# Routed experts of the last block: 128-row units with the rows stationary and the weights moving, each expert split once into a ring of three

## The diff under test

Slots are cut into 23 units of 128 rows instead of 15 tiles of 256. In `up` a unit's 128 rows stand in the array and 512 columns of w1 or w3 move, so the hidden values come out with the rows on the partitions. They are then turned by four transposes (`turn_hidden`) before `down`. Each of the eight experts is loaded and split once. The split weights stand in a ring of three; experts 0 and 1 are split by ScalarE and VectorE (one part of expert 0 by GpSimd), the other six by GpSimd alone. TensorE reads two values for every unit from SBUF into registers: the place of its expert in the ring, and how many experts must be split. The first four units are gathered by products, now of split rows, and the rows of the others are read from the scattered rows. Buffers are reused from earlier stages for rows and hidden values.

```diff
-TILE = 256
+TILE = 128
 TILES = (2 * TOK + EXPERTS * (TILE - 1)) // TILE
 SLOTS = TILES * TILE
...
+    RING = 3
+    WINDOW = 2 * TILE
+    GATHERED = 4
+    X0, T_BANK, Y_BANK = 5, 4, 7
...
-        stage = [pre.stage0, sb("stage1", [P, WC])]
-        wh = [sb(f"wh{n}", [P, WC], F32R) for n in range(2)]
-        wl = [sb(f"wl{n}", [P, WC], F32R) for n in range(2)]
-        rows = sb("rows", [P, TILES, 2, D])
-        rows_hot[1] = rows[:, 11:TILES].rearrange("p j h s -> p (j h) s")
-        xh, xl = (w[:].rearrange("p k n -> p (k n)")[:, 0:2 * KD * TILE].rearrange("p (a k t) -> p a k t", a=2, k=KD) for w in (c.wh_gated, c.wl_gated))
+        stage = [sb(f"stage{n}", [P, WC]) for n in range(2)]
+        wh = sb("wh", [P, RING * WC], F32R)
+        wl = sb("wl", [P, RING * WC], F32R)
+        rows = sb("rows", [P, TILES, D])
+        rows_hot = [w[:].rearrange("p k (a s) -> p (k a) s", s=WINDOW) for w in (c.xTh, c.xTl)]
+        last = (RING - 1) * WC
+        scratch_h, scratch_l = (w[:, last:last + NT * D].rearrange("p (t d) -> p t d", d=D) for w in (wh, wl))
+        spare_h, spare_l = (w[:].rearrange("p k n -> p (k n)") for w in (c.wh_gated, c.wl_gated))
+        xh, xl = (w[:, 0:2 * KD * TILE].rearrange("p (a k t) -> p a k t", a=2, k=KD) for w in (spare_h, spare_l))
+        hidh, hidl = (w[:, 512:512 + 2 * FF].rearrange("p (a f t) -> p a f t", a=2, f=FT) for w in (spare_h, spare_l))
         act1 = c.w_gated[:].rearrange("p k n -> p (k n)")[:, 0:1024].rearrange("p (a n) -> p a n", a=2)
-        hid = sb("hid", [P, 2, 512])
-        hidh = sb("hidh", [P, 2, FT, TILE], F32R)
-        hidl = sb("hidl", [P, 2, FT, TILE], F32R)
...
+        def turned(j):
+            return j // 2 + 1 if j < GATHERED else j - GATHERED + GATHERED // 2 + 1
+
+        def bank_rows(j, k):
+            if j == 0:
+                return ps[:, X0, k * WINDOW:(k + 1) * WINDOW].rearrange("p (a t) -> p a t", t=TILE)
+            if j < GATHERED:
+                at = k * WINDOW + j % 2 * TILE
+                return ps[:, X0 + 1, at:at + TILE].unsqueeze(1)
+            return ps[:, X0 + j % 2, k * TILE:(k + 1) * TILE].unsqueeze(1)
...
+            def load_weights(e):
+                if e == 2:
+                    sp.wait_ge(w_low, 2)
+                if e >= 2:
+                    sp.wait_ge(w_ready, e - 1)
+                sp.dma_start(stage[e % 2][:], c.dram["w_experts"][e]).then_inc(stage_in[e % 2], 16)
+
+            def load_rows(n):
+                first, last = chunks[n]
+                sp.dma_start(rows[:, first:last, :], pre.rows[first * TILE:last * TILE, :].rearrange("(n p) d -> p n d", p=P)).then_inc(rows_in[n], 16)
+
+            load_weights(0)
             load_weights(1)
             load_weights(2)
             sp.wait_ge(scattered, 16 * 2 * NT)
...
             load_rows(0)
...
+            load_weights(3)
+            for n in range(1, len(chunks)):
+                load_rows(n)
+            for j in range(TILES):
+                if 4 <= j < EXPERTS:
+                    load_weights(j)
+                sp.wait_ge(y_out, j + 1)
+                sp.dma_start(pre.outs[j * TILE:(j + 1) * TILE, :], rows[:, j, :]).then_inc(outs_in, 16)
...
+            def scratch_low(half):
+                four = slice(4 * half, 4 * half + 4)
+                pool.wait_ge(s_high, half + 1)
+                pool.tensor_tensor(scratch_l[:, four, :], c.scratch[:, four, :], scratch_h[:, four, :].bitcast(F32), ALU.subtract).then_inc(s_low, 1)
+
+            scratch_low(0)
+            scratch_low(1)
+            pool.wait_ge(w_high, 3)
+            pool.tensor_tensor(wl[:, PARTS[2]], stage[0][:, PARTS[2]], wh[:, PARTS[2]].bitcast(F32), ALU.subtract).then_inc(w_ready, 1)
             pool.wait_ge(pre.rows_zeroed, 16)
             pool.wait_ge(slots_ready, 1)
             for t in range(NT):
                 for k in range(2):
                     pool.indirect_dma_start(pre.rows, bass.IndirectOffsetOnAxis(slots[:, k, t:t + 1].bitcast(mybir.dt.uint32), 0), c.scratch[:, t, :], None).then_inc(scattered, 16)
+            pool.wait_ge(table_ready, 1)
+            for e in range(2, EXPERTS):
+                if e < RING:
+                    pool.wait_ge(t_ps, GATHERED // 2)
+                else:
+                    freed = pool.value_load(unit_end[0:1, e - RING + 1:e - RING + 2], min_val=1, max_val=TILES)
+                    pool.wait_ge(y_ps, freed)
+                    pool.sem_inc(ring_freed, 1)
+                pool.wait_ge(w_ready, e)
+                pool.wait_ge(stage_in[e % 2], 16 * (e // 2 + 1))
+                at = e % RING * WC
+                for n in range(3):
+                    cols = slice(at + PARTS[n].start, at + PARTS[n].stop)
+                    pool.tensor_copy(wh[:, cols], stage[e % 2][:, PARTS[n]]).then_inc(pool_high, 1)
+                for n in range(3):
+                    cols = slice(at + PARTS[n].start, at + PARTS[n].stop)
+                    pool.wait_ge(pool_high, 3 * (e - 2) + n + 1)
+                    low = pool.tensor_tensor(wl[:, cols], stage[e % 2][:, PARTS[n]], wh[:, cols].bitcast(F32), ALU.subtract)
+                low.then_inc(w_ready, 1)
...
+            def weight_low(e, part):
+                dve.wait_ge(w_high, 3 * e + part + 1)
+                cols = slice(e * WC + PARTS[part].start, e * WC + PARTS[part].stop)
+                return dve.tensor_tensor(wl[:, cols], stage[e][:, PARTS[part]], wh[:, cols].bitcast(F32), ALU.subtract)
+
+            weight_low(0, 0).then_inc(w_low, 1)
+            weight_low(0, 1).then_inc(w_low, 1)
...
+            link(dve.tensor_tensor(stepped[:], ended[:].unsqueeze(1).broadcast_to((1, 2, TILES, EXPERTS)),
+                                   steps[:].unsqueeze(2).broadcast_to((1, 2, TILES, EXPERTS)), ALU.mult))
+            link(dve.tensor_reduce(unit_f[:], stepped[:], X, ALU.add))
+            dve.tensor_copy(unit_at[:], unit_f[:, 0])
+            dve.tensor_copy(unit_end[:], base[0:1, :])
+            dve.tensor_scalar(unit_needs[:], unit_f[:, 1], 1.0, None, ALU.add).then_inc(table_ready, 1)
...
+            def row_low(j):
+                both = slice(0, 2) if j == 0 else slice(j % 2, j % 2 + 1)
+                dve.wait_ge(x_high, (j + 1) if j else 2)
+                need(dve, b_ps, j - 1)
+                for k in range(KD):
+                    low = dve.scalar_tensor_tensor(xl[:, both, k, :], bank_rows(j, k), pre.wcol[:, k:k + 1], xh[:, both, k, :].bitcast(F32), ALU.mult, ALU.subtract)
+                low.then_inc(x_low, 1 if j else 2)
+
+            def gate(j):
+                dve.wait_ge(b_ps, j + 1)
+                dve.wait_ge(silu_ready, j + 1)
+                need(dve, hid_ps, j - 1)
+                dve.tensor_tensor(hid[:, j % 2, :], act1[:, j % 2, :], ps[:, 2 + j % 2, :], ALU.mult).then_inc(h_ready, 1)
+
+            def hidden_low(j):
+                dve.wait_ge(hi_ready, j + 1)
+                need(dve, y_ps, j - 1)
+                dve.tensor_tensor(hidl[:, j % 2].rearrange("p f t -> p (f t)"), ps[:, T_BANK, :], hidh[:, j % 2].rearrange("p f t -> p (f t)").bitcast(F32),
+                                  ALU.subtract).then_inc(lo_ready, 1)
+
+            def leave(j):
+                dve.wait_ge(y_ps, j + 1)
+                dve.tensor_copy(rows[:, j, :], ps[:, Y_BANK, j % 2 * D:(j % 2 + 1) * D]).then_inc(y_out, 1)
...
+            dve.wait_ge(w_ready, 1)
             for j in range(TILES):
+                gate(j)
+                if j == 0:
+                    weight_low(1, 0)
+                    weight_low(1, 1)
+                    weight_low(1, 2).then_inc(w_ready, 1)
                 if j >= 1:
...
+                    hidden_low(j - 1)
+                if j + 2 < TILES:
+                    row_low(j + 2)
+                if j >= 2:
+                    leave(j - 2)
+                if 4 <= j < 4 + NT:
+                    link(dve.tensor_tensor(c.y[:, j - 4, :], c.y[:, j - 4, :], c.x[:, j - 4, :], ALU.add))
+            hidden_low(TILES - 1)
+            leave(TILES - 2)
...
+            def scratch_high(half):
+                four = slice(4 * half, 4 * half + 4)
+                act.activation(scratch_h[:, four, :], c.scratch[:, four, :], ACT.Copy).then_inc(s_high, 1)
+
+            def weight_high(e, part):
+                act.wait_ge(stage_in[e], 16)
+                cols = slice(e * WC + PARTS[part].start, e * WC + PARTS[part].stop)
+                act.activation(wh[:, cols], stage[e][:, PARTS[part]], ACT.Copy).then_inc(w_high, 1)
...
+            scratch_high(1)
+            weight_high(0, 2)
+            for part in range(3):
+                weight_high(1, part)
...
+            def silu(j):
+                act.wait_ge(a_ps, j + 1)
+                need(act, h_ready, j - 1)
+                act.activation(act1[:, j % 2, :], ps[:, j % 2, :], ACT.Silu).then_inc(silu_ready, 1)
+
+            def hidden_high(j):
+                act.wait_ge(hid_ps, j + 1)
                 need(act, y_ps, j - 1)
```

(136 more changed lines are left out.)

155 lines of the change are left out of this document (34 added, 121 removed).

## What the kernel has to compute

```python
def moe(x, gate_w, w1, w3, w2):            # L1_ffn, x: 4 x 256 tokens of 256
    xt = x.reshape(b * s, d)               # 1024 x 256
    logits = xt @ gate_w                   # 8 experts
    topv, topi = jax.lax.top_k(logits, 2)
    probs = jax.nn.softmax(topv, axis=-1)
    w = zeros_like(logits)
    for kk in range(2):
        w = w + one_hot(topi[:, kk], 8) * probs[:, kk:kk + 1]
    out = zeros_like(xt)
    for e in range(8):                     # w1, w3: 256 x 512, w2: 512 x 256
        h = silu(xt @ w1[e]) * (xt @ w3[e])
        out = out + w[:, e:e + 1] * (h @ w2[e])
    return out

attn_out = attention(rmsnorm(x, norm1_w), wq, wk, wv, wo)
h = x + attn_out
out = h + moe(rmsnorm(h, norm2_w), gate_w, w1, w3, w2)
# the network: x = layernorm(x + block(x)) for four blocks; this one is the last
```

## Where the time went without the edit

| what | before |
|---|---|
| time, median of 3 runs (lowest to highest) | 1000.94 us (998.18 to 1002.64) |
| span of the profiled execution | 1002.1 us |
| TensorE (PE) busy | 924.8 us, 92% |
| TensorE weight loads (PEld) busy | 773.9 us |
| VectorE (DVE) busy | 698.4 us, 70% |
| ScalarE (ACT) busy | 464.5 us, 46% |
| GpSimd (POOL) busy | 379.6 us, 38% |
| stretch 850 to 900 us | PE 50.0, DVE 43.1, ACT 33.5, POOL 0.0 us busy; granted clock 1.00 |
| expert weights loaded | 15 transfers of 1536 KB |

### Profiler output for the unedited kernel

One profiled execution on the slowest core, in us unless ns is written; L12 is line 12 of the kernel. 1 busy time (PEld: TensorE's weight loads), 2 busy tenths in 40 slices (PEclk: granted clock), 3 DMA queues, 4 the chain that ended last, 5 costly groups with the idle time before them and its releaser, 6 DMA issues. The chain is left out here.

```text
span 1002.1 us, 18235 instructions
## 1 busy us (share of the span) xinstructions
PE 924.8 (92%) x6978; PEld 773.9 (77%) x6987; DVE 698.4 (70%) x1178; ACT 464.5 (46%) x1047; POOL 379.6 (38%) x370
## 2 busy tenths in 40 slices
PE   9998899979999999999998799999999888999970
PEld 5675576757888888888887688889998658999960
DVE  3586779954765555575674888777887585888846
ACT  4333365634344545645454445433333334666632
POOL 2001300016766676667763365555445132000005
PEclk9999999989999999999999999999999999999985
DMA  4001000033243324333330111040000136866414
GB/s 187 1 2 32 1 2 2 2 137 111 86 130 97 108 88 125 92 108 99 97 111 27 52 45 48 17 164 1 1 2 1 63 133 211 294 215 217 163 34 124
DMA packets 56885, 85.84 MB, mean 86 GB/s; under 512 B 4960, under 2 KB 47712, under 8 KB 54624
## 3 DMA queue, kind: packets, MB, share of 16 engines
q1 hardware_dynamic: 55264, 80.48, 25.0%
q0 software_dynamic: 1536, 4.20, 1.3%
HBM read 73.65 MB, written 11.01 MB: 84 GB/s over the span
## 5 line engine op out<-in xcount | busy, mean ns | idle before, releaser
L1720 ACT ACTIVATE e_probs<-ps,e_neg_max 128x256 f32<-128x256 f32 (+1 forms) x128 | 52.2, 420 | 122.9 <-DVE e_neg_max L1646 122.9
L1216 DVE TENSOR_TENSOR d_s_m<-ps,d_decay 128x768 f32<-128x768 f32 x64 | 58.3, 952 | 41.3 <-PE ps L1403 41.1
L125 PE MATMUL ps<-xTl,d_wh 128*128 128x512 f32 x192 | 80.8, 421 | 2.8 <-POOL d_wl L1063 2.5
L125 PE MATMUL ps<-xTh,d_wh 128*128 128x512 f32 x192 | 76.2, 397 | 0.0
L125 PE MATMUL ps<-xTh,d_wl 128*128 128x512 f32 x192 | 76.1, 396 | 0.0
L1315 ACT ACTIVATE d_gated_hi<-d_gated 128x512 fp32r<-128x512 f32 x32 | 20.2, 632 | 117.9 <-DVE d_gated L1222 117.9
L1599 POOL TENSOR_TENSOR e_q_T<-xT 128x512 f32<-128x512 f32 x32 | 41.1, 1284 | 80.6 <-DVE xT L1634 80.6
L125 PE MATMUL ps<-wl_gated,f_wh 128*128 128x256 f32 x240 | 69.2, 288 | 1.4 <-DVE wl_gated L2130 0.8
L125 PE MATMUL ps<-wh_gated,f_wl 128*128 128x256 f32 x240 | 67.2, 280 | 1.4 <-issue 1.4
L125 PE MATMUL ps<-wh_gated,f_wh 128*128 128x256 f32 x240 | 67.2, 280 | 0.4 <-issue 0.4
L1205 DVE TENSOR_TENSOR wl_gated<-d_q_T,wh_gated 128x512 fp32r<-128x512 f32 x32 | 25.4, 792 | 52.1 <-ACT wh_gated L1294 52.1
(11 more groups left out here) (371 smaller groups left out, 3104.3 us busy)
## 6 DMA issues: line engine op xcount, KB each, us to landing
f_stage<-in_w_experts SPq DMA_DIRECT2D x15, 1536.0 KB
d_decay<-in_decay SPq DMA_DIRECT2D x32, 384.0 KB, 3.9
d_stage<-in_w_decay SPq DMA_DIRECT2D x32, 256.0 KB, 3.1
d_stage<-in_w_decay SPq DMA_DIRECT2D x32, 128.5 KB, 3.4
d_stage_v<-in_w_decay SPq DMA_DIRECT2D x32, 128.0 KB, 2.4
d_stage<-in_w_decay SPq DMA_DIRECT2D x32, 128.0 KB, 2.6
slot_rows<-warm SPq DMA_DIRECT2D x1, 3840.0 KB, 13.4
slot_outs<-f_rows SPq DMA_DIRECT2D x15, 256.0 KB, 2.1
```

The lines of the kernel that those rows point to most:

```text
L125: mm = pe.matmul(out, w(k), x(k), start=(n == 0), stop=(n == 3 * len(ks) - 1))
L1216: dve.tensor_tensor(s_m[:, s % 2, 2 * b:2 * b + 2, :], ps[:, 2 + 2 * b:4 + 2 * b, 0:CAUSAL], decay[:], ALU.mult).then_inc(sm_ready, 1)
L1720: ex = act.activation(probs[:, s % KEPT, i, cols], ps[:, 2 + i, cols], ACT.Exp, bias=neg_max[:, s % 4, t, i:i + 1], accum_out=sums[:, s % ...
```

## Forecast, written ahead of the run

The prediction took TensorE to set the pace in the experts, and summed 1001 - 28 (less padding) + 9 (register reads) = 982 us, 8 times in 10 between 962 and 1001 us; faster by over 0.5% with 0.80.

## On the chip

Faster: a run takes 1.5% less time than it did.

| | before | after |
|---|---|---|
| time, median (lowest to highest) | 1001.79 us (998.18 to 1002.72) | 986.10 us (984.72 to 987.73) |
| ratio of the times | | 0.9852, 95% interval 0.9835 to 0.9870 |
| span of the profiled execution | 1002.1 us | 983.9 us |
| PE busy / DVE / ACT / POOL | 924.8 / 698.4 / 464.5 / 379.6 us | 899.7 / 652.3 / 421.6 / 451.6 us |
| expert weights loaded, 1536 KB each | 15 | 8 |

The change makes the kernel 15.7 us faster. The median of the kernel before now holds a fourth run, taken beside the kernel after. The chain of waits of the kernel after answers the earlier trace rows; its columns are start us, us, what.

A forecast was written before the change was run, and what follows sets the result against it.

The forecast's parts named there:

- 28 us saved by less padding: Expert stage: 3840 slots become 2944, so it ends near 941 instead of 972.0 us; with a longer pipeline drain, 28 us saved.
- 9 us charged for register reads: TensorE's two register reads a unit, mostly hidden by queued 512-column products: 0.4 us charged for 22 units, 9 us.
- The main cause, fewer slots: TensorE in the experts: columns per row stay the same; padding goes, 15 x 256 = 3840 slots become 23 x 128 = 2944.
- A unit of 128 rows was put at 4.9 us: TensorE, one unit: 12 x 0.236 + 12 x 0.118 + 6 transposes of 0.11, that is 4.9 us.
- the prediction counted 103 us: From the scattered rows' landing to the experts' end: 20 ups (56.8), 23 downs (32.7), 126 transposes (13.9), 103 us.
- The count of 126 transposes: Transposes said to remain on TensorE once the scattered rows land: 126, taking 13.9 us of the 103 us.
- Wider products alone give nothing: TensorE's products: 0.46 ns a column and the same columns per row, so widening them by itself gains nothing.
- Rows of the scattered tokens land at 837.6 us in both kernels: Ahead of unit 4, the first to need them: scattered rows land at 837.6 us before and after the change.
- the 1.0 us taken from SyncE: On SyncE a DMA needing one register read was issued 1.0 us after the cast that made the value ended.
- the strongest way to a slower kernel: Both register reads of every unit exposed at 1.0 us each: 44 us against 28 saved, 1017 us; slower given 0.11.
- GpSimd just keeps ahead, the ring covers small experts: GpSimd splits six experts at 11.2 us each against TensorE's 12 to 15 us an expert; ring of three covers small ones.

## Review

### Why the prediction was right, and which two terms of it were wrong

The forecast was 982 us, from 28 us saved by less padding and 9 us charged for register reads. The time is 986.1 us. The main cause was forecast, and the size came out near by luck, because two errors nearly cancelled: the first scattered rows are used 11.3 us later than the sum had them (848.9 against 837.6), and the 9 us of reads were not spent.

**The main cause, fewer slots: right.** The prediction said that the columns per row stay the same and that only 3840 against 2944 slots count. With 30 units of 128 rows instead of 23, which is the slots of the kernel before, the new form took 1019.2 us, slower than the 1000.7 us of the old form beside it. A unit of 128 rows was put at 4.9 us and takes 4.87; two of them are 9.74 us where the old tile of 256 took 8.96. The difference is about what the eight transposes of the hidden rows take, 0.88 us. From the first scattered rows to the end of the experts the prediction counted 103 us, and it is 105.4 (848.9 to 954.3), against 126.2 before (845.9 to 972.0). That is 20.8 us less, and it is where the gain of the kernel comes from. (The count of 126 transposes holds four that lie ahead of this stretch; 122 are left, 0.4 us less.) Of the 2.4 us above the count, 1.6 are products at a lower clock behind the wait for the rows.

**Wider products alone give nothing: right down to 256 columns, not at 128.** With 256 moving columns instead of 512 the kernel took 988.2 us, with 128 columns 1034.0 us. A product of 128 columns takes 0.11 us, almost as long as one of 256. So letting the weights move is very likely needed for units of 128 rows: with the old roles the moving side would be 128 rows wide, and `up` would be the same 48 products of 128 columns, 2.5 us more a unit against 0.4 us of transposes saved. This is an estimate; no run keeps the old roles with units of 128. Nor does a run split the weights anew for every unit. With VectorE making the subtractions, as in the kernel before, it would not keep pace: three subtractions of 1.22 us and the gate, the low parts and the copy of a unit (0.69, 0.69, 0.69 and 0.42 us) come to 6.2 us of VectorE, an estimate, against the 4.87 us of TensorE. So the single split brings no gain of its own but seems to be what lets the smaller units run at TensorE's pace.

**"Rows of the scattered tokens land at 837.6 us in both kernels": wrong.** The row read for it was ScalarE going on at 837.60 us after a wait. The program has it wait there for the second tile's rows, gathered by products, which end near 833.2 us; what held it the rest of the time the trace doesn't name. It cannot be the scattered rows, which were asked for only at 837.41 us, landed 2.7 us later and were first used at 845.88 us, without a wait. In the kernel after they are asked for at 846.21 us, 8.8 us later, and used at 848.93 us, after TensorE has waited 7.1 us for them. About half of the 8.8 us is shown to be GpSimd's: three subtractions of 2.35 us, put beside the router, held three small operations of VectorE up by 5.0 us in all, and the stretch from the norm's first statistics to the slots took 22.0 us instead of 17.3. With those subtractions moved to VectorE it fell to 17.7 us, the rows were asked for 3.9 us earlier, and the kernel took 981.6 us, 4.5 us less. This cost was in no term of the sum. But the wait of TensorE only fell from 7.1 to 5.9 us, since TensorE's own work starts earlier too. The other delays are 1.6 us that were there before the router and 2.5 us by which the sixteen scatters take longer; their causes are open.

**9 us for the register reads: wrong, they cost nothing that the trace shows.** TensorE has no gap ahead of the transposes that follow them. With two more reads a unit the kernel took 989.4 us, and with four more 1015.2 us. The step from four to six puts a read at 0.6 to 0.7 us, less than the 1.0 us taken from SyncE. The near absence of one from two to four fits some 2.2 us of reads being hidden, an estimate (four reads of 0.6, less the 0.15 us a unit that they cost), within the 2.8 us of the twelve products queued in front. So the strongest way to a slower kernel, both reads exposed, was far off: it took six reads a unit to come near its 1017 us.

**GpSimd just keeps ahead, the ring covers small experts: right.** A split of one expert by GpSimd takes 10.0 to 10.5 us, forecast 11.2, and TensorE never waits for one. With two places in the ring instead of three the kernel took 1048.2 us: TensorE waited 48.1 us for splits.

The ledger of the two profiled executions: first scattered rows used 3.1 us later, the stretch behind them 20.8 us shorter, the tail 0.5 us shorter (30.1 against 29.6), in all 18.2 us, the spans' difference (1002.1 to 983.9). The medians differ by 15.7 us.

The wait for the rows can be filled. With the subtractions on VectorE and six units gathered by products instead of four the kernel took 978.5 us, ratio 0.978 to the kernel before; that is not clear of the 981.6 us with the subtractions on VectorE alone.

### What to carry to other kernels

Where one engine is busy without a gap, count what it must do, not how: a smaller tile paid here through 23% fewer slots, and products that move 128 columns instead of 256 or more would have eaten the gain. Work given to an idle engine still has to be placed: GpSimd's splits never held TensorE up, while three of its subtractions beside a chain of small VectorE operations cost 4.5 us. The rows that a later stage waits for have to be traced to the transfer that brings them: a start of some engine near that time is not their landing. A register read is best put behind a queue of long products, and the last wait in the profile's list should be checked against the program before it is taken for the cause.

### What the runs showed of the hardware

- **VectorE waits for GpSimd on operations with two inputs in SBUF.** The long ones ended with GpSimd's subtraction, while a copy out of PSUM and a reduction beside the first of them kept their 0.23 and 0.22 us. Beside the splits, the additions of two SBUF tensors took 791 ns on average instead of 420 ns before, while products with one input in PSUM kept their 0.69 us. The Trainium skill (SBUF — State Buffer, section "SBUF: two separate sides") states it as an exclusive lock for the whole instruction against VectorE operations with two SBUF inputs; the trace agrees (2.27 us for an operation of 0.22). These are the groups of VectorE, 820 us to the end of the experts, of the kernel after:

```profile
L2191 DVE TENSOR_TENSOR f_hid<-w_gated,ps 128x512 f32<-128x512 f32 x23 | 15.8, 688 | 42.2 <-PE ps L125 42.2
...
L2227 DVE TENSOR_TENSOR y<-y,x 128x256 f32<-128x256 f32 x8 | 6.3, 791 | 0.0
```

and of the kernel before:

```profile
L2161 DVE TENSOR_TENSOR y<-y,x 128x256 f32<-128x256 f32 x8 | 3.4, 420 | 0.0
```

- **A wait costs more than its length.** After the 7.1 us for rows the granted clock of 849.0 to 855.4 us was 0.69, and 24 products took 5.78 us instead of 4.21. Behind a wait of 3.2 us in the kernel with units 4 and 5 read from x it was 0.50 for 3.1 us. Behind a wait of 10.5 us, with two places in the ring, it was 0.54 for twelve products, 5.3 us instead of 2.8. In the kernel with six gathered units the clock of 835 to 850 us was 1.00.
- **Products with a new stationary block each had a floor near 0.11 us.** Products of 128 columns started every 0.111 us, those of 256 every 0.118. The Trainium skill (TensorE: Matmul & The Clock Gate, section "LDWEIGHTS (loading the stationary operand)") gives P / 1.2 ns for loading P columns, which is an estimate of 107 ns for 128. The trace agrees with it as a floor, though no run here kept a block standing to show that the load is what sets it.
- **Register reads on TensorE hide behind queued products.** Behind twelve products of 2.8 us, two reads a unit left no gap, four cost 3.3 us over 22 units, six 29 us.
